# First hidden layer's blocks over other steps, and GpSimd's low parts after VectorE's last split

### What does this kernel compute?

```python
# x: (16, 512, 128) f32; 16 heads of 8; hidden width 512; weights of the gated part are -1, 0, 1 with a scale per row
def attn(x):
    q, k, v = split_heads(x @ qkv_w + qkv_b)
    a = softmax(einsum('bnhd,bmhd->bhnm', q, k) * 8 ** -0.5)
    return einsum('bhnm,bmhd->bnhd', a, v) @ proj_w + proj_b
def ffn(x):
    h = silu(tlin(x, w1_w, w1_s)) * tlin(x, w2_w, w2_s)
    h = gelu(tlin(h, h1_w, h1_s))      # first hidden layer, 512 x 512
    h = gelu(tlin(h, h2_w, h2_s))      # second hidden layer, 512 x 512
    return tlin(h, w3_w, w3_s)
x = x + layernorm(attn(layernorm(x)))
x = x + layernorm(ffn(layernorm(x)))
```

### What was edited?

Three things move. (1) The first layer's four blocks take 6, 4, 6 and 4 steps where they took 4, 4, 8 and 4; the matmuls are the same, and their number in each pair of steps from 44 on goes from 6, 6, 6, 6, 3, 3, 3, 3, 6, 6 to 4, 4, 4, 6, 6, 4, 4, 4, 6, 6. (2) TensorE's waits and ScalarE's emptying steps follow that plan. (3) GpSimd makes the low parts of `hid_b` ahead of placing the second group of values, and waits before them for VectorE's last low part of the gated values. The last batch keeps its own plan.

```diff
@@ -39,7 +39,7 @@
 
 H1_LAST = [(0, 44, 6), (1, 50, 6), (2, 56, 8)]
 H2_STEPS = [(0, 4, 4), (1, 8, 4), (2, 12, 8), (3, 20, 10)]
-H1_STEPS = [(0, 44, 4), (1, 48, 4), (2, 52, 8), (3, 60, 4)]
+H1_STEPS = [(0, 44, 6), (1, 50, 4), (2, 54, 6), (3, 60, 4)]
 
 MAX_TURNED = {10: 1, 26: 2, 43: 3, 58: 4}
 ORDER = [f[0] for f in FILLS]
@@ -572,11 +572,11 @@
                         pe.wait_ge(hid_lo_dve, 3 * (b - 1) + 1)
                     hidden(b, "h1", h1T, hid_a, H1_LAST, u)
                 elif u >= 44 and valid(b - 1):
-                    if u < 47:
-                        wait(pe, hid_hi_done, 6 * (b - 1) + u - 42)
-                    if u == 46:
-                        wait(pe, hid_lo_pool, 5 * (b - 1) + 1)
-                    if u == 47:
+                    if u < 48:
+                        wait(pe, hid_hi_done, 6 * (b - 1) + u - 43)
+                    if u == 48:
+                        wait(pe, hid_lo_pool, 5 * (b - 1) + 2)
+                    if u == 49:
                         wait(pe, hid_lo_pool, 5 * (b - 1) + 3)
                         wait(pe, hid_lo_dve, 3 * (b - 1) + 1)
                     hidden(b, "h1", h1T, hid_a, H1_STEPS, u)
@@ -908,7 +908,7 @@
                     wait(act, gelu_done, 4 * (b - 2) + 3 + half)
                     nc.scalar.activation(hid_b[:, 0, 2 * half:2 * half + 2, :], acts[:, 2 * half:2 * half + 2, :],
                                          ACT.Identity).then_inc(last_hi_done, 1)
-                steps = (49, 55, 63) if isinstance(b, int) and b == LAST else (47, 51, 59, 63)
+                steps = (49, 55, 63) if isinstance(b, int) and b == LAST else (49, 53, 59, 63)
                 if u in steps and valid(b - 1):
                     o = steps.index(u)
                     empty(b, f"h1_{o}", pre[:, o, :], scale=sh1[:, o:o + 1])
@@ -1443,11 +1443,13 @@
                     for o in range(HC - 1):
                         pool.wait_ge(hid_hi_done, 6 * (b - 1) + o + 1)
                         split_hidden(hid_a, gated, slice(o, o + 1)).then_inc(hid_lo_pool, 1)
-                place_v(b + 1, 1)
                 if valid(b - 2):
+                    if valid(b - 1):
+                        pool.wait_ge(hid_lo_dve, 3 * (b - 1) + 1)
                     for half in (0, 1):
                         pool.wait_ge(last_hi_done, 2 * (b - 2) + half + 1)
                         split_hidden(hid_b, acts, slice(2 * half, 2 * half + 2)).then_inc(last_lo_done, 1)
+                place_v(b + 1, 1)
                 if valid(b + 2):
                     inverse_deviation(LN_IN, b + 2)
                 place_v(b + 1, 2)
```

### What did one profiled run look like?

One profiled execution on the slowest core, in us unless ns is written; L12 is line 12 of the kernel. 1 busy time (PEld: TensorE's weight loads), 2 busy tenths in 40 slices (PEclk: granted clock), 3 DMA queues, 4 the chain that ended last, 5 costly groups with the idle time before them and its releaser, 6 DMA issues.

```text
span 1458.6 us, 25803 instructions
## 1 busy us (share of the span) xinstructions
PE 1381.7 (95%) x7623; PEld 712.8 (49%) x7623; DVE 1100.8 (75%) x1918; ACT 1006.5 (69%) x1702; POOL 491.6 (34%) x636
## 2 busy tenths in 40 slices
PE   7999999999999999999999999999999999999977
PEld 4444444444545454444545444454544445454467
DVE  4867778687877868797886869788687977857374
ACT  0556678777787877777786767778677777866743
POOL 2111323343442334344232334423243442322233
PEclk9999999999999999999999999999999999999999
DMA  6030312112031211203021120302112031210000
GB/s 139 13 59 17 56 20 43 31 39 35 12 63 19 51 29 37 36 11 61 17 52 28 37 36 11 61 17 53 28 37 37 10 61 19 45 30 20 12 0 23
DMA packets 54487, 51.26 MB, mean 35 GB/s; under 512 B 10264, under 2 KB 36376, under 8 KB 54424
## 3 DMA queue, kind: packets, MB, share of 16 engines
q1 hardware_dynamic: 54432, 50.57, 18.3%
HBM read 11.68 MB, written 4.19 MB: 11 GB/s over the span
## 4 chain that ended last, share of the span: by engine, by line
PE 62%; DVE 20%; ACT 7%; issue 7%; SPq 2%; DMA 1%; DVEq 1%; POOL 0%; ACTq 0%; POOLq 0%
PE fill_ps L488 25%; PE o_ps L642 12%; PE sT_ps L610 11%; DVE maxes L1163 9%; PE s_ps L629 3%; PE fill_ps L448 3%; DVE gated L1136 2%; PE fill_ps L504 2%; DVE o_chan L1043 2%; ACT acts L838 2%; ACT probs L925 2%; PE fill_ps L525 2%; PE sT_ps L488 2%; DVE gated L1129 2%; ACT L925 1%
## 5 line engine op out<-in xcount | busy, mean ns | idle before, releaser
L1163 DVE TENSOR_REDUCE maxes<-s_ps 128x2 f32<-128x1024 f32 x506 | 615.1, 1216 | 258.5 <-PE s_ps L629 257.6
L925 ACT ACTIVATE probs<-sT_ps 128x512 f32<-128x512 f32 x1024 | 556.7, 598 | 287.3 <-PE sT_ps L610 285.3
L610 PE MATMUL sT_ps<-q_rows,k_rows 26*128 26x512 f32 x1024 | 276.1, 496 | 9.7 <-ACT probs L925 8.0
L642 PE MATMUL o_ps<-probs,v_cols 128*16 128x512 f32 x2048 | 272.9, 606 | 1.7 <-ACT o_group L833 1.7
L610 PEld LDWEIGHTS sT_ps<-q_rows,k_rows 26*128 26x128 f32 x1024 | 103.1, 182 | 331.2 <-issue 190.8
L629 PE MATMUL s_ps<-k_rows,q_rows 24*128 24x512 f32 x1012 | 253.2, 496 | 10.9 <-DVE maxes L1163 8.6
L488 PE MATMUL fill_ps<-hid_a,h1T 128*128 128x512 f32 x720 | 214.7, 424 | 18.2 <-DVE hid_a L1050 13.2
L488 PE MATMUL fill_ps<-hid_a,h2T 128*128 128x512 f32 x708 | 211.7, 415 | 0.3 <-POOL hid_a L1393 0.3
L488 PEld LDWEIGHTS fill_ps<-hid_a,h1T 128*128 128x128 f32 x720 | 123.8, 190 | 78.8 <-issue 47.8
L1393 POOL TENSOR_TENSOR hid_a<-acts,hid_a 128x512 fp32r<-128x512 f32 x32 | 45.9, 1454 | 282.1 <-DVE hid_a L1050 259.6
L488 PEld LDWEIGHTS fill_ps<-hid_a,h2T 128*128 128x128 f32 x708 | 120.8, 188 | 39.7 <-issue 21.3
(11 more groups left out here) (207 smaller groups left out, 1756.0 us busy)
## 6 DMA issues: line engine op xcount, KB each, us to landing
q_rows<-q_split SPq DMA_DIRECT2D x256, 48.0 KB
k_rows<-k_split SPq DMA_DIRECT2D x256, 48.0 KB
o_chan<-o_group SPq DMA_DIRECT2D x256, 32.0 KB
x_in<-in_L_attn_x SPq DMA_DIRECT2D x16, 256.0 KB, 2.8
x_res<-in_L_attn_x SPq DMA_DIRECT2D x16, 256.0 KB, 3.2
out_x<-y_out SPq DMA_DIRECT2D x15, 256.0 KB, 3.2
q_rows<-max_rows SPq DMA_DIRECT2D x128, 8.0 KB
gated<-in_L_ffn_h_w SPq DMA_DIRECT2D x1, 1024.0 KB, 8.4
```

What stands on the lines that cost most here:

```text
L610: nc.tensor.matmul(sT_ps[:, sT_bank(u), :], k_rows[strip, g, P * kt:P * kt + P], q_rows[strip, g, :], start=True, stop=True).then_inc(sT_d ...
L642: last = nc.tensor.matmul(o_ps[32 * i:32 * i + 2 * D, :], v_cols[:, kt, 4 * g + i, :], probs[:, t % 2, i, :], start=(kt == 0), stop=(kt == 3))
L925: nc.scalar.activation(probs[:, t % 2, i, :], sT_ps[:, sT_bank(u), :], ACT.Exp, scale=SCALE).then_inc(exp_done, 1)
L1163: nc.vector.reduce_max(maxes[:, g % 2, qt, i:i + 2], banks, AX.X).then_inc(max_done, 1)
```

### What were the times without the change?

| | before |
|---|---|
| time, median of 3 runs | 1460.5 us (1460.31 to 1468.41) |
| the profiled execution: time, span | 1460.39 us, 1458.6 us |
| TensorE busy (matmul) | 1381.7 us, 95% |
| TensorE weight load | 712.8 us, 49% |
| VectorE busy | 1100.8 us, 75% |
| ScalarE busy | 1006.5 us, 69% |
| GpSimd busy | 491.6 us, 34% |
| chain that ended last | TensorE 62%, VectorE 20%, ScalarE 7%, issue 7% |
| granted TensorE clock | 0.987 |

### What was expected?

TensorE, with 95% of the span, was taken as the limit; -0.1 us a batch over 14 batches, about -1.4 us, plus a little from GpSimd's later low parts, gave 1458.5 us, with 1452 to 1465 holding it 8 times in 10.

### Faster or slower?

New time over old: 0.9971, so close to no change.

| | before | after |
|---|---|---|
| median of 20 runs each | 1461.47 us (1457.78 to 1468.41) | 1457.66 us (1453.09 to 1462.40) |
| ratio after / before, 95% interval | | 0.9971 [0.9958, 0.9983] |
| mean granted TensorE clock of the timed runs | 0.9858 and 0.9875 (23 and 17 other runs of the same kernel, on two chips) | 0.9892 |
| the profiled execution: time, span, clock | 1460.39 us, 1458.6 us, 0.987 | 1461.25 us, 1459.4 us, 0.984 |

The change makes the kernel 0.3% faster, about 4 us. The profiled execution of after is one of its slowest runs, with a mean granted clock of 0.984; its time must not be set against that of before.

What follows compares the result with a forecast made beforehand.

Steps and rivals of the forecast that it cites:

- a batch 0.1 us shorter: Whole batch: -1.0 + 0.5 + 0.4 = -0.1 us, over 14 batches about -1.4 us.
- TensorE's late start in steps 44 to 47: Steps 46 and 47 run six matmuls 0.97 us late; with two a step, step 48 begins about 1.0 us earlier.
- VectorE's maximum: Ahead of step 48: VectorE's next maximum, 1.22 us, becomes the limit once the high parts are no longer waited for.
- GpSimd's placement of the values, moved away: Beside VectorE's work: placement took 2.04 us; moved away, it lets the cast end some 0.25 us earlier.
- Four matmuls move to later steps: About 0.27 us each, not saved but moved; two hidden in the scores' round trip, the others cost about 0.5 us.
- The round trip of the scores: In step pairs without the value product: scores to the maximum's end, some 1.9 us, the shortest such a pair can be.
- The bank that all four blocks use turns round at steps 50 and 54: TensorE waits some 0.4 us at step 54 for ScalarE's emptying; at step 50 the round trip hides it.
- GpSimd's later low parts: They no longer meet VectorE's split, giving a little more beyond the about -1.4 us of 14 batches.

### Why was the prediction right, and what it missed?

The prediction was 1458.5 us with 1452 to 1465 around it, within 1%; 20 runs gave 1457.66 us, a ratio of 0.9971 [0.9958, 0.9983] to before. The time and the direction held. The main cause of the gain is not in its sum, and the step that the sum rests on, a batch 0.1 us shorter, didn't come: in that the direction was luck.

**Main cause.** Before, TensorE's granted clock fell from 2.4 to 1.2 GHz for about 3.3 us in some batches, right behind the steps 44 to 47 of the 64 in a batch, in which the first hidden layer waits for VectorE's split of the gated values and TensorE had stood idle for 1.26 of 5 us (3.74 us busy). Such a batch took 86.1 instead of 84.56 us. Batches without a fall are no shorter after the change (84.63 us), so the gain isn't in the steady schedule; over the timed runs the mean granted clock is 0.9892, and of before it was 0.9858 in 23 runs on one chip and 0.9875 in 17 on another. That these falls get rarer is read from this mean clock. The profiled executions are too few to show it by count: two of before have four and two falls at this place, and the one of after, one of its slowest runs, has three.

What the clock is worth, as an estimate: a difference of 0.0017 to 0.0034 is 0.0034 x 1459 us / 0.5 = 9.9 us less at the lower clock, or half of that, and at 1.54 us lost for 3.3 us it gives 2.3 to 4.6 us. Beside it stand +0.07 us in each of 14 batches (+1.0 us) and about -0.5 us in the last batch: -1.8 to -4.1 us in all, against -3.8 us measured between the medians. The start of the kernel isn't in this sum. Runs at equal clock say how far it holds: at 0.987 five runs of after took 1460.2 us on average, and runs of before 1461.2 us (seven, on the first chip) and 1460.3 us (four, on the second); at 0.989 three runs of each took 1457.1 and 1459.6 us (the second chip for before). So the gain goes with the clock in good part, but how far is uncertain: at equal clock between almost nothing and 2.5 us of it is left, and that isn't accounted for.

What shows that idle time at this place costs through the clock, and not through the waits: the kernel before with four extra, useless matmuls a batch in this idle time ran at a ratio of 0.9956 [0.9943, 0.9969], with a mean clock of 0.9918, no fall there in any steady batch, and batches as long as ever (84.52 to 84.59 us).

**What a page says of such idling.** In the Trainium skill the page "TensorE: Matmul & The Clock Gate", section "A second HAM failure mode: psum-queue depth-cycling", tells of a kernel whose TensorE idles briefly but often between groups of matmuls and whose clock swings between its two levels. The traces here agree: no single gap of before in steps 44 to 47 is over 1 us (0.97 us is the longest), and the clock falls all the same.

**Which half of the change did it.** GpSimd's half alone (order and wait) gave a ratio of 0.9947 [0.9930, 0.9963]; the first layer's new steps alone gave 0.9989 [0.9974, 1.0004]. So the gain is GpSimd's, and the new steps give nothing sure. Together they came to 0.9971, and the batch without a fall was 84.48 us with GpSimd's half, 84.66 us with the new steps and 84.63 us with both: the new steps cost 0.1 to 0.15 us a batch, some 2 us of 14 batches. That the whole is slower than GpSimd's half alone is what this cost says; the two intervals overlap by a little, and the two weren't measured side by side. How GpSimd's half raised the mean clock (0.9900 against 0.9858) is not shown: TensorE's idle time in the 5 us ahead of the falls went only from 1.26 to about 1.2 us.

**The steps of the prediction, one by one.** A batch's mark is here the start of GpSimd's low part of the attention output, which comes at the same place in each batch.

- *TensorE's late start in steps 44 to 47 goes, and step 48 begins about 1.0 us earlier.* Right in kind: the scores of step 48 came 44.28 us behind the batch's mark before (767.35 - 723.07) and 43.41 us after (772.40 - 728.99), 0.87 us earlier. VectorE's maximum was the next limit, as forecast: TensorE's idle time for it grew from 8.6 to 15.7 us over the kernel.
- *GpSimd's placement of the values, moved away, lets VectorE's cast end 0.25 us earlier.* Mis-sized: 0.07 us. Only the cast got faster (0.50 to 0.43 us). The gating operation ahead of it stayed at 0.85 to 0.87 us; it runs beside GpSimd's low part of the third chunk (768.13 to 769.40 us in after), which the change doesn't move.
- *Four matmuls move to later steps and cost 0.5 us more.* Right in kind. It wasn't measured by itself; what the other terms leave of the batch's length is some 0.6 us. (The round trip of the scores behind this term is 1.83 us by its rows, 772.39 to 774.22 us, and not 1.9 us.)
- *The bank that all four blocks use turns round at steps 50 and 54 without a value product between; 0.4 us at step 54, hidden at step 50.* Right: the wait at step 54 is 0.34 us, and all waits for the bank are 5.1 us, 0.36 us a batch.
- *Sum: -0.1 us a batch.* The batch at full clock went from 84.56 to 84.63 us, +0.07 us. The step gained 0.13 us less than forecast and the moved matmuls cost about 0.1 us more, in a sum of three terms that nearly cancel. The forecast of "a little faster" held because of something that is not in it: **the granted clock as a term of its own.** It wasn't in the sum at all. Four batches of 85.4 to 86.1 us among others of 84.5 us in the profile before would have shown it.
- *GpSimd's later low parts no longer meet VectorE's split.* Named, and given about 0.6 us. In the steady batches of before they miss each other by a hair: the split ends at 765.38 us and GpSimd's low parts start at 765.46 us. In the last batch they met: the split took 2.77 us instead of 0.69 us, and TensorE waited 0.44 us for it. That cost the last batch about 0.5 us (138.42 us from its mark to the end of the span before, 137.95 us after, with two falls in each).

**What the new wait is worth.** With GpSimd's new order but without its wait for VectorE's split, the kernel took 1533.84 us, a ratio of 1.0502 [1.0480, 1.0524]: the cast took 2.40 us and the split 2.72 us, and the clock fell in every steady batch. Before, the placement of the values (2.04 us) stood between by chance and kept GpSimd's long operations off the cast. The change takes that out of the way and puts a wait in its place. The page "SBUF — State Buffer", section "Who interferes with whom", says in the Trainium skill that a VectorE operation which needs the port that it shares with GpSimd waits until GpSimd's running instruction is over. The trace agrees: the cast, begun at 799.33 us behind a GpSimd operation of 798.90 us, ended at 801.73 us, and GpSimd's two operations took 5.03 us together, so the first ended near 801.4 us.

**What stays open.** Why the clock falls in some batches and not in others with the same idle time: before, TensorE was busy 3.74 of the 5 us ahead of a fall, and 3.73 of the same 5 us in a batch without one. The idle time doesn't order the kernels either: with the new steps alone it was busy 4.01 of 5 us there, and every second batch fell. Before, falls began at 849.9, 1020.5 and 1191.2 us, two batches apart, but also one batch later, at 1276.5 us; and the number differs from run to run, so how many a given run has can't be told from the schedule. Four useless matmuls a batch in the waits of the kernel after gave 0.9977 [0.9961, 0.9992], not less than after, with falls in the last batch instead; the reason for those wasn't looked for by a run. And in the profiled executions the kernels with the new steps reach the second mark at 218.66 to 220.16 us and those with the old ones at 214.76 to 216.69 us, a cost of the start that no run takes apart.

### What carries over to other kernels?

Divide the span into its repeated units, and compare those with and without a fall of the granted clock, before summing busy and idle times: here 84.56 against 86.10 us held more than the whole schedule change. Where TensorE is the limit and idles briefly at one place, a few useless matmuls there show in one run whether the waits or the clock are the cost. Here they took 6.5 us off the kernel before, and nothing that can be told from none off the kernel after. When a short operation on GpSimd is moved away, look at which long one takes its place beside VectorE's work, and hold that back with a wait.

### What did the hardware show that I had not expected?

- TensorE's clock fell to 1.2 GHz with 3.74 of the 5 us ahead of the fall busy and no gap over 1 us, and cost about 1.5 us a time (0.9 us in a batch of the kernel after). With 4.72 of 5 us busy at the same place it did not fall in any steady batch. Between these two the order isn't plain: with 4.01 it fell in six batches of one execution, with 3.8 in one.
- Two GpSimd operations of 2.5 us stretched a VectorE cast from 0.43 to 2.40 us and a split from 0.69 to 2.72 us, while four short ones (0.22 us each when undisturbed) stretched the cast only to 0.50 us and took 2.04 us themselves instead of 0.88 us.
- Through the clock such a collision costs more than itself: 2.86 + 1.04 us of waiting, where there had been 0.97 us, made a batch 5.4 to 6.4 us longer.
